# A recommendation tower on one core: the first 14 couples of fields in two passes, one for each block of the batch, and the kinds of the units as a written list

## What was changed

For couples 0 to 13 of half 0 the gathers of block 0 are issued first, then those of block 1 (28 and 28). A first part (part 0) holds those units of couples 4 to 13 that need only block 0 (14 units, 11 of kind V and 3 of kind S); a second part (part 1) holds the rest of these couples; all else is part 2, with its units as before. A couple with units in part 0 is transposed once for each block, and its weights are loaded twice. The gathers behind the first 56 begin at unit 14. The number of units stays 200. Their kinds are written down as three strings, one for part 0 and one for each half; "-" is a place of four fields whose two blocks are done together in part 1. The kinds by count:

| kind | T | C | S | V | H |
|---|---|---|---|---|---|
| before | 72 | 20 | 54 | 3 | 51 |
| after | 74 | 20 | 47 | 31 | 27 |

```diff
--- before.py
+++ after.py
@@ -30,19 +30,21 @@
 TURN_BACK = 6
-TURNS_BACK = [0, 0, 0, 0, 0, 0, 0, 0, 2, 2, 4, 4]
-PAIRED_FROM = 12
-
-GATHER_FIRST, GATHER_FROM, GATHER_STEP = 10, 6, 5
+TURNS_BACK = [1, 0, TURN_BACK]
+
+GATHER_FROM, GATHER_STEP = 14, 5
 APART, LAYER_STEP = 3, 4
-NO_SCALAR = 14
-
 LAST_UNITS = 13
-SHARES = [(0, 0.55, 0.35, 0.1, 0.0), (14, 0.42, 0.33, 0.0, 0.25)]
+
+
+FIRST = 14
+KINDS = ["VVSVVSVV-SV--VVV-V",
+         "CTCTVCSVTCVTVVCSVTTSTCSTTTTTVSCSTTSTTSHTTTCSSTTSHTTTTTSHSSCTTTTSSTTSHTTHVSSTCTTVHHSHST",
+         "CTCTSHCHVSVTCHSTHSVHCSVSVHSHHTCSHVHTVSTTHSCSHHSTTTTTTSSTCSVSHTTTTTSSTTHSCTTSHTTTTSHHSSVSHTCVVTTTTTTT"]
 def cut_units(N, E, BB):
...
@@ -53,43 +55,46 @@
-    owed = {by: 0.0 for by in "TSVH"}
     units, stretches = [], []
-    total = 2 * sum((n - n % 2 + 2) // 4 * 2 - (n - n % 2) // 2 % 2 + n % 2 for n in range(N // 2))
-
-    def add(**d):
-        at = [x for x in SHARES if x[0] <= len(units)][-1][1:]
-        for by, share in zip("TSVH", at):
-            owed[by] += share
-        if d["by"] != "C":
-            owed[d["by"]] -= 1
-        else:
-            owed["T"] -= 1
-        units.append(dict(d, q=len(stretches) - 1))
-
+    kinds = [iter(x) for x in KINDS]
+
+    def stretch(s, n, part):
+        stretches.append({"s": s, "n": n, "part": part, "first": len(units), "w": 0 if n % 2 == 0 else 3 * E})
+
+    def add(by, may, **d):
+        assert by in may
+        units.append(dict(d, by=by, q=len(stretches) - 1))
+
+    one_block = {}
+    for n in range(4, FIRST):
+        stretch(0, n, 0)
+        for m in range(0, n - n % 2 - 3, 4):
+            by = next(kinds[0])
+            one_block[(n, m)] = by != "-"
+            if by != "-":
+                add(by, "SVH", s=0, n=n, m=m, c=0)
+        stretches[-1]["end"] = len(units)
     for s in range(2):
         for n in range(N // 2):
-            stretches.append({"s": s, "n": n, "first": len(units), "w": 0 if n % 2 == 0 else 3 * E})
+            stretch(s, n, 1 if s == 0 and n < FIRST else 2)
+            row = kinds[1 + s]
             if n % 2:
-                add(s=s, n=n, by="C")
+                add(next(row), "C", s=s, n=n)
             many = n - n % 2
             for m in range(0, many, 4):
+                by = next(row)
                 if many - m < 4:
-                    add(s=s, n=n, by="T", m=m)
-                    continue
-                at = [x for x in SHARES if x[0] <= len(units)][-1][1:]
-                last = n == N // 2 - 1 and (s == 1 or m + 8 > many - 4)
-                if last or owed["T"] + at[0] >= 1:
-                    add(s=s, n=n, by="T", m=m)
-                    add(s=s, n=n, by="T", m=m + 2)
+                    add(by, "T", s=s, n=n, m=m)
+                elif stretches[-1]["part"] == 1 and one_block[(n, m)]:
+                    add(by, "SVH", s=s, n=n, m=m, c=1)
+                elif stretches[-1]["part"] == 1 or by == "T":
+                    add(by, "T", s=s, n=n, m=m)
+                    add(next(row), "T", s=s, n=n, m=m + 2)
                 else:
-                    for c in range(2):
-                        at = [x for x in SHARES if x[0] <= len(units)][-1][1:]
-                        may = [by for by, share in zip("SVH", at[1:]) if share > 0 and (by != "S" or len(units) < total - NO_SCALAR and units[-1]["by"] != "S")]
-                        by = max(may, key=lambda by: owed[by])
-                        add(s=s, n=n, by=by, m=m, c=2 * s + c)
+                    add(by, "SVH", s=s, n=n, m=m, c=2 * s)
+                    add(next(row), "SVH", s=s, n=n, m=m, c=2 * s + 1)
             stretches[-1]["end"] = len(units)
-    assert len(units) == total
+    assert all(next(x, None) is None for x in kinds)
     for s in range(2):
...
@@ -222,21 +227,23 @@
         return at + step
+
     turn_of = {}
-    for q in range(1, NQ):
-        s, n = stretches[q]["s"], stretches[q]["n"]
-        at = stretches[q]["first"]
-        if s == 1 or n >= PAIRED_FROM:
+    for q in range(NQ):
+        d = stretches[q]
+        s, n, part = d["s"], d["n"], d["part"]
+        if part == 2:
             if n % 2 == 0:
-                turn_of[(s, n)] = turn_of[(s, n + 1)] = ("xx", s, n)
-                place(min(at, stretches[q + 1]["first"] - 1) - TURN_BACK - (2 if s == 1 and n < 6 else 0), ("xx", s, n), down=True)
+                turn_of[q] = turn_of[q + 1] = ("xx", s, n)
+                place(min(d["first"], stretches[q + 1]["first"] - 1) - TURN_BACK - (2 if s == 1 and n < 6 else 0), ("xx", s, n), down=True)
             continue
-        turn_of[(s, n)] = ("x", s, n)
-        at -= TURNS_BACK[n]
-
-        bank_at.setdefault(at, []).append(("x", s, n))
+        if part == 0 and d["first"] == d["end"]:
+            continue
+        turn_of[q] = ("xa" if part == 0 else "xb" if ("xa", s, n) in turn_of.values() else "x", s, n)
+
+        at = max(d["first"] - TURNS_BACK[part], 0 if part == 0 else stretches[[x["part"] for x in stretches].index(1)]["first"])
+        bank_at.setdefault(at, []).append(turn_of[q])
         taken.add(at)
-    turn_of[(0, 0)] = ("x", 0, 0)
     after = 0
     for g in sorted(range(counts[0][0], G[0]), key=lambda g: group_end(0, g)):
         after = place(max(after, group_end(0, g) + 1), ("group", 0, g))
...
@@ -297,11 +304,12 @@
     gather_at = {}
     at = GATHER_FROM
-    for s, n in [(0, n) for n in range(GATHER_FIRST, NC)] + [(1, n) for n in range(NC)]:
-        for x in range(2):
-            gather_at.setdefault(at + x * GATHER_STEP // 2, []).append((s, 2 * n + x))
-        assert at + GATHER_STEP < [u for u in bank_at if turn_of[(s, n)] in bank_at[u]][0]
-        at += GATHER_STEP
+    for q in range(NQ):
+        if stretches[q]["part"] == 2:
+            for x in range(2):
+                gather_at.setdefault(at + x * GATHER_STEP // 2, []).append((stretches[q]["s"], 2 * stretches[q]["n"] + x))
+            assert at + GATHER_STEP < [u for u in bank_at if turn_of[q] in bank_at[u]][0]
+            at += GATHER_STEP
     with ExitStack() as ctx:
         def sb(name, shape, dt=F32):
...
@@ -426,21 +435,21 @@
                                pattern=[[-1, P]], channel_multiplier=1).then_inc(ident_ready, 1)
             pool.wait_ge(ids_in, 16)
-            def gather(s, f):
-                for c in range(s * PER, (s + 1) * PER):
-                    pool.indirect_dma_start(
-                        emb[:, c, f, :], None, tables[f],
-                        bass.IndirectOffsetOnAxis(ap=rows_id[:, c, f:f + 1].bitcast(U32), axis=0),
-                    ).then_inc(gathered[s][f // 2], 16)
-
-            for n in range(GATHER_FIRST):
-                gather(0, 2 * n)
-                gather(0, 2 * n + 1)
+            def gather(s, f, c):
+                pool.indirect_dma_start(
+                    emb[:, c, f, :], None, tables[f],
+                    bass.IndirectOffsetOnAxis(ap=rows_id[:, c, f:f + 1].bitcast(U32), axis=0),
+                ).then_inc(first_gathered[f // 2] if s == 0 and c == 0 and f < 2 * FIRST else gathered[s][f // 2], 16)
+
+            for c in range(PER):
+                for f in range(2 * FIRST):
+                    gather(0, f, c)
             for u in range(NU):
                 for s, f in gather_at.get(u, []):
                     pool.wait_ge(multiplied, u)
-                    gather(s, f)
+                    for c in range(s * PER, (s + 1) * PER):
+                        gather(s, f, c)
                 if units[u]["by"] == "H":
                     pool.wait_ge(multiplied, u + 1)
...
@@ -459,12 +468,18 @@
                     pe.wait_ge(abank_free, events[0])
                 events[0] += 1
-            def turn_x(s, n, many):
+            def turn_x(what, s, n):
+                many = 2 if what == "xx" else 1
+                blocks = {"xa": [0], "xb": [1]}.get(what, range(PER))
                 for x in range(many):
-                    pe.wait_ge(gathered[s][n + x], 16 * 2 * PER)
+                    first = s == 0 and n + x < FIRST
+                    if first:
+                        pe.wait_ge(first_gathered[n + x], 32)
+                    if what != "xa":
+                        pe.wait_ge(gathered[s][n + x], 16 * 2 * (PER - 1 if first else PER))
                 take_abank()
                 for x in range(many):
-                    for c in range(PER):
+                    for c in blocks:
                         last = pe.transpose(abank[:, x * PB + c * P:x * PB + (c + 1) * P],
                                             emb[:, s * PER + c, 2 * (n + x):2 * (n + x) + 2, :].rearrange("p i e -> p (i e)"), ident[:])
                 last.then_inc(abank_full, 1)
...
@@ -573,7 +590,7 @@
                 s, n = d["s"], d["n"]
                 if u == stretches[d["q"]]["first"]:
                     x_load += 1
-                    pe.wait_ge(abank_free, bank_count[turn_of[(s, n)]])
+                    pe.wait_ge(abank_free, bank_count[turn_of[d["q"]]])
```

(14 more changed lines are left out.)

## What the kernel has to compute

```python
e = jnp.stack([tbl_f[ids[:, f]] for f in range(40)], axis=1)      # 512 x 40 x 64
p, q = e[:, rowidx], e[:, colidx]                                 # all pairs i < j
z = jnp.einsum('bie,fie,bif->bi', p, param, q)                    # 512 x 780
h = jnp.concatenate([z, dense_ctx], axis=1)
h = jnp.maximum(h @ W_top1 + b_top1, 0.0)                         # 796 -> 512
h = jnp.maximum(h @ W_top2 + b_top2, 0.0)                         # 512 -> 256
y = h @ W_top3                                                    # 256 -> 1
```

## Where the time went without the edit

| what | value |
|---|---|
| time, median of 3 runs (lowest, highest) | 347.33 us (343.98, 347.4) |
| the profiled execution: its own time | 348.65 us |
| the profiled execution: its span | 346.8 us |
| TensorE (PE) busy | 307.7 us, 89% |
| VectorE (DVE) busy | 260.9 us, 75% |
| ScalarE (ACT) busy | 231.2 us, 67% |
| GpSimd (POOL) busy | 217.2 us, 63% |
| moved by DMA | 35.57 MB, mean 103 GB/s |
| mean granted TensorE clock | 0.98 |

### Profiler output for the unedited kernel

The page is one execution under the profiler, slowest core; times in us unless marked ns, Lnnn a source line. Parts: engine busy times, 40 slices in busy tenths (PEclk is TensorE's granted clock), DMA queues, the critical chain, the costliest instruction groups (busy, mean ns, idle before and its releaser), DMA issues.

```text
span 346.8 us, 7011 instructions
## 1 busy us (share of the span) xinstructions
PE 307.7 (89%) x2192; PEld 157.7 (45%) x2192; DVE 260.9 (75%) x278; ACT 231.2 (67%) x1783; POOL 217.2 (63%) x217
## 2 busy tenths in 40 slices
PE   0349847987999999999999999989999999999997
PEld 0123313443544444435554635554544534456665
DVE  0024782993999989999887697867789999986450
ACT  1000764675699779989735998893889988990003
POOL 5777777887688888888876867864686322220000
PEclk9999996996999999999999999999999999999999
DMA  3132485552444423511145443318433234000000
GB/s 78 27 98 72 135 259 176 159 136 99 124 138 141 153 63 112 173 31 38 24 118 126 149 136 102 120 65 306 159 107 127 74 123 148 2 1 3 0 2 0
DMA packets 12935, 35.57 MB, mean 103 GB/s; under 512 B 4705, under 2 KB 5985, under 8 KB 11618
## 3 DMA queue, kind: packets, MB, share of 16 engines
q1 hardware_dynamic: 7778, 29.88, 25.9%
q0 software_dynamic: 5120, 5.25, 7.3%
HBM read 35.12 MB, written 0.00 MB: 101 GB/s over the span
## 4 chain that ended last, share of the span: by engine, by line
PE 56%; issue 14%; DVE 14%; POOL 10%; ACT 3%; DMA 3%; DVEq 0%
PE upsum L596 18%; DVE prod L665 12%; PE upsum L591 12%; POOL emb L431 10%; PE zbank L546 9%; PE upsum L490 4%; PE abank L490 4%; PE abank L468 3%; ACT prod L703 2%; DMA emb<-tbl,rows_id 2%; PE upsum L558 2%; DVE z L639 2%; PE upsum L562 1%; PE abank L526 1%; PE upsum L615 1%
## 5 line engine op out<-in xcount | busy, mean ns | idle before, releaser
L703 ACT ACTIVATE prod<-prod 128x64 f32<-128x64 f32 x864 | 206.4, 242 | 7.2 <-DVE prod L665 6.5
L431 POOL DMA_INDIRECT emb<-tbl,rows_id x160 | 151.6, 948 | 53.0 <-issue 38.4
L703 ACT ACTIVATION_READ_ACCUMULATOR prod<-prod 128x1 f32 x864 | 162.8, 188 | 0.0
L665 DVE TENSOR_TENSOR prod<-upsum,emb 128x1024 f32<-128x1024 f32 x108 | 128.2, 1218 | 25.3 <-PE upsum L596 25.1
L596 PE MATMUL upsum<-w,xT 64*128 64x512 f32 x432 | 115.6, 635 | 3.6 <-DVE prod L665 2.6
L665 DVE TENSOR_TENSOR prod<-upsum,xT 128x1024 f32<-128x1024 f32 x72 | 85.8, 1217 | 24.1 <-PE upsum L591 24.1
L448 POOL TENSOR_TENSOR prod<-prod 128x512 f32<-128x512 f32 x51 | 64.9, 1275 | 39.0 <-DVE prod L665 38.4
L591 PE MATMUL upsum<-xT,w 64*128 64x256 f32 x576 | 79.0, 401 | 2.0 <-DVE prod L665 1.3
L591 PEld LDWEIGHTS upsum<-xT,w 64*128 64x128 f32 x576 | 55.0, 192 | 28.8 <-issue 14.1
L596 PEld LDWEIGHTS upsum<-w,xT 64*128 64x128 f32 x432 | 38.0, 190 | 48.4 <-issue 24.1
L546 PE MATMUL zbank<-prod,sel 128*32 128x256 f32 x696 | 51.7, 392 | 0.0
(11 more groups left out here) (42 smaller groups left out, 158.3 us busy)
## 6 DMA issues: line engine op xcount, KB each, us to landing
w<-W_top SPq DMA_DIRECT2D x2, 1792.0 KB, 9.4
emb<-tbl,rows_id POOLq DMA_INDIRECT x160, 2.5
w<-param SPq DMA_DIRECT2D x2, 1248.0 KB
w<-param SPq DMA_DIRECT2D x2, 1152.0 KB
w<-param SPq DMA_DIRECT2D x2, 1120.0 KB
w<-param SPq DMA_DIRECT2D x2, 1024.0 KB
w<-param SPq DMA_DIRECT2D x2, 992.0 KB
w<-param SPq DMA_DIRECT2D x2, 896.0 KB
```

The costliest lines, as they stand in the source:

```text
L431: pool.indirect_dma_start(emb[:, c, f, :], None, tables[f], bass.IndirectOffsetOnAxis(ap=rows_id[:, c, f:f + 1].bitcast(U32), axis=0),).th ...
L665: dve.tensor_tensor(to.rearrange("p (h q) -> p h q", h=2), t[:], f.broadcast_to([P, 2, BANK]), ALU.mult).then_inc(multiplied, 1)
L703: last = act.activation(ring[:, x * E:(x + 1) * E], ring[:, x * E:(x + 1) * E], ACT.Copy, accum_out=z_view(u)[:, x:x + 1])
```

## On the chip

New time over old: 1.0066, so slower.

| | before | after |
|---|---|---|
| time, median of 42 runs each (lowest, highest) | 345.98 us (343.59, 348.88) | 349.91 us (345.91, 357.38) |
| ratio | | 1.0066, 95% interval 1.0039 to 1.0092 |
| span of the profiled execution | 346.8 us | 345.7 us |

The change made the kernel slower, by about 0.7%. Of the 42 runs of the changed kernel, 17 were slow ones of 351.3 to 357.4 us with a mean granted clock of 0.95 to 0.97, and the ratio goes by the other 25, whose median is 347.85 us. The profiled execution after took 347.51 us, less than the 348.65 us of the profiled one before; so the two profiles show where time moved, and not the 0.7%. (The table of the changed kernel's kinds further up has 47 units of kind S; there are 48, so that the five kinds add up to 200. And the slow gather of the earlier trace rows, issued at 47.02 us, is the 36th, the last of couple 8 for both blocks.)

The account below looks back on a forecast made before the run. The kernel was taken as bound by slowly arriving gathers up to about 90 us, later by a full TensorE. Gains of 10 us for the lead and 2 us for waits gave 347 - 12 = 335 us, range 323 to 347.

Parts of the forecast that it names:

- block 0 first gives VectorE 30 us of work by 54 us: Start of the kernel: block 0's early gathers give VectorE 30 us of work, nearly all before 54 us, against 20 before.
- 22 us of work ahead: At 90 us VectorE was expected some 22 us of work ahead, 13 of these being the eleven reductions.
- The rival: From 20 to 60 us repeated and tower loads delay gathers; VectorE loses its lead, keeps 18 us of reductions: 353 us; slower by over 1%: 0.14.
- A lead of seven units, worth 10 us: At 90 us VectorE is about 7 units ahead, each worth 1.4 us of TensorE later: 10 us gained.
- 2 us for a gap in which TensorE waited at 77 us: Between 77 and 81 us TensorE worked 0.4 of 4 us; removing such waits was to gain 2 us.
- The kinds add 18 us of reductions to VectorE, most of it into slack: V from 3 to 31, H from 51 to 27 adds 18 us to VectorE's total, mostly where it has slack.
- Ten weight loads repeated, 5.7 MB: Ten weight loads repeated, some 5.7 MB, while the DMA moved 123 GB/s on average, 227 GB/s in its fullest stretch.

## Review

### Why the prediction was wrong

335 us was forecast (323 to 347), and a median of 349.91 us over all runs measured: by the ratio slower by 0.7% instead of faster by 3.5%.

**The main cause.** What kept the change from being a gain is where five bulk loads stand in SyncE's queue. The tower's weights and biases, 2.3 MB, are asked for ahead of the tenth weight load. In the kernel before that is from 44.7 to 47.1 us, and the next weight load is asked for only at 58.39 us, so none stands behind them. With the new order the tenth load is that of couple 13 in the first pass, at 40.6 us, and TensorE needs it a few us later. It took 11.25 us, where with the tower's loads at the start it took 6.6 us at most; TensorE stood still for 7.07 us, VectorE behind it for 5.28 us, and TensorE came out with a granted clock of 0.63. With only the tower's loads asked for 18 weight loads later the changed kernel took 340.17 us, with them asked for at the start 340.97 us; in the kernel before, moving them to ahead of the same couple's weights changed nothing (347.20 against 347.41 us). So about 8 us, 2.3% of the time, hang on the place of these five loads, more than the rest of the change was worth (1.6%, or 5.7 us).

**The step that failed: block 0 first gives VectorE 30 us of work by 54 us.** The amount was right, the availability was not. The forecast looked at the gathers alone and took the weights as present. VectorE had 23.7 us of work done by 54 us against 19.8 before, and with the tower's loads late it had 29.8 us. At 90 us it was to be 22 us of work ahead, 13 of them reductions, which makes 7 units. It was 11.1 us of work ahead (56.5 against 45.4), but it had also spent 14.1 us more on reductions, and counted by its multiplies it was 1.4 units behind.

**The rival.** The prediction named the repeated loads together with the tower's as the strongest way to a slower kernel, and gave a kernel slower by over 1% a chance of 0.14; the measured 0.7% falls among the outcomes within 1%, which had 0.16. It looked for the harm in late gathers. These did come late, the seven issued from 39.6 to 47.1 us in 5.0 to 7.4 us, but TensorE's long wait there was for a weight load, and the price was smaller than the 353 us it gave. What should have raised the chance was countable from the source: the tower's loads are tied to the number of a weight load (the tenth), and the change alters which load the tenth is (couple 10's before, couple 13's after). A smaller slip, without weight in the sum: the gather that landed after 6.87 us was taken for the fortieth, of couple 9; it is the 36th, of couple 8.

**A lead of seven units, worth 10 us, and 2 us for a gap in which TensorE waited at 77 us.** With the collision gone (tower's loads late) the lead at 90 us was 5 units and the gain 347.41 - 340.17 = 7.2 us by the medians, 5.7 us by the ratio. So each unit was worth 1.1 to 1.4 us, near the 1.4 us forecast, and the lead was forecast 2 units too large. VectorE was then full from 30 to 50 us (9.9 and 10.0 of 10 us), and its own chain of multiplies and V reductions set the pace. The 2 us for the gap do not show beside that lead; most likely the sum counted them twice, since the gap's absence is part of how the lead arises, but no run takes the two apart.

**The kinds add 18 us of reductions to VectorE, most of it into slack.** The 18 us were right (55.7 against 38.1 us of reductions). For the order of the kernel before, the slack was shown by itself: that kernel with the new kinds alone took 346.94 against 347.41 us. For the changed order it is not shown: there 14 of the 18 us are spent by 90 us, and with the tower's loads late they stand in the chain while VectorE is full. Whether fewer of kind V there would have given the two missing units was not tried.

**Ten weight loads repeated, 5.7 MB.** The total rose by 5.73 MB (35.57 to 41.30). Their volume cost nothing that can be measured once the tower's loads were elsewhere: with 9 of the 10 repeats cut to a stub the time was 340.68 against 340.17 us.

### What to carry to other kernels

When a change reorders the work, list everything whose place is counted in that order (here "ahead of the tenth load") and ask who stands right behind it now: a bulk load without a deadline belongs in a stretch where the next load on its queue can wait. A stretch that becomes less bound by one supply is bound by the next, so a forecast of a lead has to check all the inputs of the units, here gathers, weights and transposes. And a control on the kernel before is worth its run: the same 2.3 MB were harmless where no weight load was asked for in the next 11 us and the gathers held TensorE in any case.

### What the runs showed of the hardware

- With bulk loads queued the core's DMA moved 360 GB/s over 12.5 us at a share of 0.99, well above the 227 GB/s on which the prediction rested. The Trainium skill ("DMA: Bandwidth & Descriptors", section "Specifications") puts the ceiling of the fabric at 435 GB/s; this average lies below it.
- The gathers, on GpSimd's queue, were slowed too, but by less: those issued from 30 to 60 us landed in a median 3.7 us against 2.6 us over the whole span, the seven issued from 39.6 to 47.1 us in 5.0 to 7.4 us, and GpSimd kept its pace of one each 1.25 us, while the 864 KB of weights behind the tower's loads on SyncE's queue took 11.25 us.
- Issuing the tower's five loads kept SyncE busy from 37.56 to 40.56 us. The weight load behind them, whose slot was free at 39.1 us, was asked for at 40.60 us.
